# Two-layer block on one core: the feed-forward phase reordered across batches, its bias and residual summed by transfers, all loops written out

## The edit

All loops over batches, in both phases and on every engine, become straight code with constant semaphore values. In the feed-forward phase the next batch's tokens are held in a second buffer, their statistics are taken one batch earlier, and their transposes and the first product (four slices of three matmuls) stand between h tiles 5 to 12 of the current batch (10 to 17 in batch 0). The output tiles of a batch stand behind the third h tile of the next one. `y` is no longer added by GpSimd: one transfer sets it to b2 in all rows, and a second one adds the batch's tokens into it. The matmul that spread b2 over all partitions, and its copy, are gone. Cut to its core:

```diff
@@ -357,12 +357,10 @@
                 return splits(AHEAD) + sofar
             return splits(AHEAD) + splits(USES["first"]) + (b - 1) * splits(USES["mid"]) + sofar
 
-        def steps(eng, step):
-
+        def unrolled(step):
             step(0, "first")
-            with eng.Fori(0, (B - 2) // 2) as pair:
-                step(pair * 2 + 1, "mid", 1)
-                step(pair * 2 + 2, "mid", 0)
+            for b in range(1, B - 1):
+                step(b, "mid", b % 2)
             step(B - 1, "last")
...
-            steps(sp, step)
+            unrolled(step)
...
-        pT = sb("pT", [P, 2, S], F32R)
+        pT = sb("pT", [P, 2, 2, S], F32R)
...
+        tokens = (kept.vc[:, 0, :, :], kept.vc[:, 1, :, :])
...
+        def turned_at(j):
+            return {(10 if j == 0 else 5) + t: t for t in range(NT)}
+
+        def product_at(j):
+            return {(14 if j == 0 else 9) + k: k for k in range(NK)}
+
+        def normalised_at(j):
+            return {(7 if j == 0 else 1) + t: t for t in range(NT)}
+
+        def is_loaded(b):
+
+            return x_loaded[b % 2], (b + 1) // 2 * (16 * NT)
+
+        STATS_AT = {11 + t: t for t in range(NT)}
+        STATS_FIRST = {2 + t: t for t in range(NT)}
...
-                    for t in range(NT):
-                        sp.wait_ge(y_ready, j * NT + t + 1)
-                        load(j + 1, t)
...
+            def set_bias():
+
+                sp.dma_start(y[:, :, :], kept.b2.rearrange("(a t n) -> a t n", a=1, t=1).to_broadcast([P, NT, D])).then_inc(y_set, 16)
+
+            load(1)
+            set_bias()
+            load(2)
+            for j in range(1, B):
+                if j + 2 < B:
+                    sp.wait_ge(normed, j * NT)
+                    load(j + 2)
+                store(j - 1)
+                set_bias()
+            store(B - 1)
...
-                for t in range(NT):
-                    pool.tensor_tensor(y[:, t, :], xa[:, t, :], b2_all[:, :], ALU.add).then_inc(y_ready, 1)
-                if not last:
-                    rstds(j)
...
+            for j in range(B):
+                pool.wait_ge(y_set, (j + 1) * 16)
+                pool.dma_start(y[:, :, :], x1_dram[j:j + 1, :, :].rearrange("a (t p) d -> p (a t) d", p=P),
+                               accum_op=ALU.add).then_inc(y_ready, 16)
+                if j == 0:
+                    rstds(1)
+                if j + 2 < B:
+                    rstds(j + 2)
...
+                    if not last and m == after:
+                        p_hi(j)
+                if not last and after > NF:
+                    p_hi(j)
...
+            def result_tile(j, t):
+                if j:
+                    dve.wait_ge(stored, j * (16 * NT))
+                dve.wait_ge(gen_ready, use(j, ("o", t)) + 1)
+                dve.wait_ge(y_ready, (j + 1) * 16)
+                nc.vector.tensor_tensor(result[:, t, :], bank(j, ("o", t))[:, :], y[:, t, :], ALU.add).then_inc(evacuated, 1)
...
+            for j in range(B):
                 tiles = j * NF
+                last = j == B - 1
+                after = max(product_at(j)) + 1
                 for m in range(NF):
                     dve.wait_ge(h_rounded, tiles + m + 1)
                     minus(hT[:, m % RING, 1, :], gelu[:, m % RING, :], hT[:, m % RING, 0, :]).then_inc(h_split, 1)
-                    if not last:
-                        if 4 <= m < 4 + NT:
-                            norm_stats(j, m - 4)
-                        if m == 4 + NT - 1:
-                            mean_and_variance(j)
-                        if 8 < m <= 8 + NT:
-                            normalise(j, m - 9)
-                        if m in T_AT:
-                            tile_lo(j, T_AT[m])
+                    if j and m < 2:
+                        result_tile(j - 1, 2 * m)
+                        result_tile(j - 1, 2 * m + 1)
+                    if last:
+                        continue
+                    if j == 0 and m in STATS_FIRST:
+                        norm_stats(1, STATS_FIRST[m])
+                    if m in normalised_at(j):
+                        normalise(j + 1, normalised_at(j)[m])
+                    if m in turned_at(j):
+                        tile_lo(j, turned_at(j)[m])
+                    if m == after:
+                        p_lo(j)
+                    if j + 2 < B and m in STATS_AT:
+                        norm_stats(j + 2, STATS_AT[m])
+                if not last and after >= NF:
+                    p_lo(j)
...
+            def first_product(j, k):
+
+                if k == 0:
+                    claim(j, "p")
+                    pe.wait_ge(evacuated, use(j, ("x", NT - 1)) + 1)
+                ps = bank(j, "p")
+                for i, i2 in TERMS:
+                    done = nc.tensor.matmul(ps[:, :], u1[:, i, k, :], xnT[:, i2, k, :], start=(k == 0 and (i, i2) == TERMS[0]),
+                                            stop=(k == NK - 1 and (i, i2) == TERMS[-1]))
+                if k == NK - 1:
+                    done.then_inc(gen_ready, 1)
+
+            def outputs(j):
+                pe.wait_ge(q_split, j + 1)
+                for t in range(NT):
+                    ps = claim(j, ("o", t))
+                    for n, (i, i2) in enumerate(TERMS):
+                        done = nc.tensor.matmul(ps[:, :], qT[:, i, t * P:(t + 1) * P], v2[:, i2, :], start=(n == 0), stop=(n == 2))
+                    done.then_inc(gen_ready, 1)
+
-            nc.tensor.matmul(bank(None, False, "b2")[:, :], ones_row[:, :], b2_row[:, :], start=True, stop=True).then_inc(gen_ready, 1)
             for t in range(NT):
                 tile(None, t)
-            first_product(None)
-
-            def step(j, last):
+            for k in range(NK):
+                first_product(None, k)
+            for j in range(B):
                 tiles = j * NF
-
-                pe.wait_ge(evacuated, (use(None, False, "p") if isinstance(j, int) and j == 0 else use(j - 1, False, "p")) + 1)
+                last = j == B - 1
+                pe.wait_ge(evacuated, use(j - 1 if j else None, "p") + 1)
                 for m in range(NF + LAG):
                     if m < NF:
-                        if not (isinstance(j, int) and j == 0 and m < BANKS):
+                        if tiles + m >= BANKS:
                             pe.wait_ge(gelu_done, tiles + m + 1 - BANKS)
-                        summed(h_ps[m % BANKS], [(v1[:, i, m * P:(m + 1) * P], pT[:, i2, :]) for i, i2 in TERMS]).then_inc(h_ready, 1)
+                        for n, (i, i2) in enumerate(TERMS):
+                            done = nc.tensor.matmul(h_ps[m % BANKS][:, :], v1[:, i, m * P:(m + 1) * P], pT[:, j % 2, i2, :],
+                                                    start=(n == 0), stop=(n == 2))
+                        done.then_inc(h_ready, 1)
+                    if j and m == OUT_AT:
+                        outputs(j - 1)
                     if m >= LAG:
                         n = m - LAG
-                        if n == 0 and not (isinstance(j, int) and j == 0):
-                            pe.wait_ge(q_split, j)
                         pe.wait_ge(h_split, tiles + n + 1)
                         for i, (w, a) in enumerate(TERMS):
                             done = nc.tensor.matmul(q_ps[:, :], u2[:, w, n, :], hT[:, n % RING, a, :],
                                                     start=(n == 0 and i == 0), stop=(n == NF - 1 and i == 2))
                         done.then_inc(h_used, 1)
-                    if not last and m in T_AT:
-                        tile(j, T_AT[m])
-                if not last:
-                    first_product(j)
-                pe.wait_ge(q_split, j + 1)
-                for t in range(NT):
-                    ps = claim(j, last, ("o", t))
-                    summed(ps, [(qT[:, i, t * P:(t + 1) * P], v2[:, i2, :]) for i, i2 in TERMS]).then_inc(gen_ready, 1)
-
-            step(0, False)
-            with pe.Fori(1, B - 1) as j:
-                step(j, False)
-            step(B - 1, True)
+                    if not last and m in turned_at(j):
+                        tile(j, turned_at(j)[m])
+                    if not last and m in product_at(j):
+                        first_product(j, product_at(j)[m])
+            outputs(B - 1)
```

More of the change, by code:

```diff
@@ L61, in __init__ @@
         self.xn = sb("xn_first", [P, NT, D])
-        self.b2_row = sb("b2_row", [1, D])
-        self.spare = sb("spare", [P, D])
+        self.spare = sb("spare", [P, 2, D])
         self.vc = sb("vc", [P, 2, NT, D])
@@ L77, in attention_phase @@
 def attention_phase(nc, kept, x, ctx_in, Wq, bq, Wk, bk, Wv, bv, Wo, bo, x1_dram, U1, V1, b1, U2, V2, b2):
+    kept.b2 = b2
     with ExitStack() as ctx:
@@ L422, in step @@
                         sp.dma_start(kept.xa[:, t, :], x1_dram[0:1, t * P:(t + 1) * P, :].rearrange("a p d -> (a p) d")).then_inc(xa_loaded, 16)
```

(148 more changed lines are left out.)

1 line of the change is left out of this document (removed).

## The program it belongs to

```python
x = x + xattn(layernorm(x), ctx, ctx, Wq, bq, Wk, bk, Wv, bv, Wo, bo)   # causal softmax
n = layernorm(x)
P = n @ U1                    # 512 -> 128
H = gelu(P @ V1 + b1)         # 128 -> 2048, tanh approximation
Q = H @ U2                    # 2048 -> 128
return x + Q @ V2 + b2        # 128 -> 512
```

## The kernel as it stood

| What | Value |
|---|---|
| time, median of three runs | 1087.53 us (1085.94 to 1088.76) |
| the profiled execution's own time | 1086.51 us |
| its span in the trace | 1084.7 us |
| TensorE matmul busy | 1019.2 us, 94% of the span |
| VectorE, ScalarE, GpSimd busy | 643.0, 681.2, 531.2 us |
| mean granted TensorE clock | 0.984 |

### Its profile

The page is one execution under the profiler, slowest core; times in us unless marked ns, Lnnn a source line. Parts: engine busy times, 40 slices in busy tenths (PEclk is TensorE's granted clock), DMA queues, the critical chain, the costliest instruction groups (busy, mean ns, idle before and its releaser), DMA issues. The chain is left out here.

```text
span 1084.7 us, 23225 instructions
## 1 busy us (share of the span) xinstructions
PE 1019.2 (94%) x7952; PEld 770.6 (71%) x7952; DVE 643.0 (59%) x1720; ACT 681.2 (63%) x1353; POOL 531.2 (49%) x435
## 2 busy tenths in 40 slices
PE   5899999999998999999899999999677999999998
PEld 4677777777776777777677777776455777777776
DVE  4445556556654655665465566546574777777775
ACT  3457666666765666676566667665544667766665
POOL 1154665576565557656555765666731212222220
PEclk9899999999999999999999999999888999999999
DMA  6300110201111020111102012002402111222211
GB/s 238 111 2 1 40 40 31 89 2 53 66 40 43 31 89 2 50 69 40 43 31 89 2 50 69 2 1 96 120 15 63 59 40 57 77 77 77 77 39 39
DMA packets 33713, 58.58 MB, mean 54 GB/s; under 512 B 5699, under 2 KB 6211, under 8 KB 33477
## 3 DMA queue, kind: packets, MB, share of 16 engines
q1 hardware_dynamic: 33604, 57.17, 15.8%
HBM read 40.39 MB, written 16.78 MB: 53 GB/s over the span
## 5 line engine op out<-in xcount | busy, mean ns | idle before, releaser
L694 DVE CUSTOM_DVE_ANT_0 score_ps<-score_ps,causal_add 128x128 f32<-128x128 f32 (+3 forms) x512 | 234.5, 527 | 103.2 <-PE score_ps L916 102.8
L556 ACT ACTIVATE turned<-ring 128x512 f32<-128x512 f32 (+1 forms) x256 | 135.5, 568 | 221.4 <-PE ring L923 221.2
L471 POOL TENSOR_TENSOR fold<-probs 128x1024 f32<-128x1024 f32 (+1 forms) x126 | 178.7, 1428 | 165.4 <-ACT probs L566 165.1
L566 ACT ACTIVATE probs<-score_ps,shift 128x128 f32<-128x128 f32 (+3 forms) x512 | 234.4, 552 | 4.2 <-DVE shift L694 4.2
L923 PE MATMUL ring<-ident,probs 128*128 128x128 f32 x1280 | 180.8, 278 | 6.9 <-DVE xnT L679 3.9
L923 PEld LDWEIGHTS ring<-ident,probs 128*128 128x128 f32 x1280 | 141.7, 140 | 43.4 <-issue 19.7
L471 POOL TENSOR_TENSOR fold<-fold 128x512 f32<-128x512 f32 (+1 forms) x94 | 137.4, 1462 | 5.4
L685 DVE COPY turned<-ring 128x512 f32<-128x512 f32 (+1 forms) x96 | 62.1, 646 | 119.7 <-PE ring L923 117.9
L1181 DVE TENSOR_TENSOR hT<-gelu,hT 128x512 fp32r<-128x512 f32 x128 | 103.6, 829 | 35.0 <-ACT hT L1165 34.3
L1158 ACT ACTIVATE gelu<-psf,b1c 128x512 f32<-128x512 f32 x128 | 88.3, 690 | 45.0 <-PE psf L1253 42.9
L1289 PE MATMUL psf<-hT,wkT 128*128 128x512 f32 x384 | 110.9, 404 | 4.1 <-DVE hT L1181 3.9
(11 more groups left out here) (125 smaller groups left out, 1372.7 us busy)
## 6 DMA issues: line engine op xcount, KB each, us to landing
vc<-in_ctx_dram SPq DMA_DIRECT2D x8, 1024.0 KB, 5.3
xbuf<-in_x_dram SPq DMA_DIRECT2D x8, 1024.0 KB, 5.4
xres<-in_x_dram SPq DMA_DIRECT2D x8, 1024.0 KB, 5.4
x_scratch<-xres SPq DMA_DIRECT2D x32, 256.0 KB, 2.0
vc<-x_scratch SPq DMA_DIRECT2D x32, 256.0 KB, 2.7
out_dram<-result SPq DMA_DIRECT2D x32, 256.0 KB, 2.2
probs<-in_L_xattn_Wk_dram SPq DMA_DIRECT2D x1, 1024.0 KB, 7.7
probs<-in_L_xattn_Wq_dram SPq DMA_DIRECT2D x1, 1024.0 KB, 7.9
```

What stands on the lines that cost most here:

```text
L471: pool.tensor_tensor(out, in0, in1, ALU.add).then_inc(done, 1)
L556: nc.scalar.activation(turned[:, (slot - 1) % 2, j, 0:width], bank(kind, ("t", slot, j))[:, 0:width], ACT.Copy).then_inc(leaves(kind, ("t" ...
L566: done = nc.scalar.activation(probs[:, par, h, c0:c1], score_ps[:, h, c0:c1], ACT.Exp, scale=-1.0, bias=shift[:, par, h, i:i + 1])
L694: done = nc.vector.tensor_tensor_reduce(out=score_ps[:, h, c0:c1], in0=score_ps[:, h, c0:c1], in1=causal_add[:, S - (c1 - c0):S], scale=1. ...
```

## Expected

The prediction took TensorE to bound both phases, so only its gaps matter; 6 us (returns) + 2 (b2 matmuls) + 11 (batch boundaries) = 19 us off, giving 1068.5 us, between 1059 and 1080.

## Timing with the edit

The edit cost 0.82% of the run time.

The change made the kernel slower: 1095.15 us (median of five runs, 1094.69 to 1097.44) against 1087.57 us for the kernel before, a ratio of 1.0082 (95% interval 1.0069 to 1.0094). The profiled execution took 1095.1 us, its span is 1093.1 us, and the mean granted clock of TensorE is 0.973 instead of 0.984.

The account below looks back on a forecast made before the run.

Parts of the forecast that it names:

- The step that failed: Feed-forward batch boundary: first product ready long before, output matmuls filling the time of the first h tiles; within the 11 us.
- The boundary of the batches: Feed-forward loop: h tiles and the sum for Q wait there; 1.6 us for each of seven boundaries, 11 us off.
- GpSimd's additions were not on this path: Feed-forward batch boundary: GpSimd's adds not on the path, replacing transfers have nearly a whole batch to land; no gain counted.
- The returns of the loops: Attention phase: TensorE waits for its instruction stream at each return of the pair loop; straight code takes 6 us off.
- The matmuls that spread b2: Entry of the feed-forward phase: two matmuls holding TensorE, and the copy behind them, go; 2 us off.
- The rival that was named: Feed-forward batches: VectorE overloaded or accumulating transfer late, output banks hold TensorE 4 us in seven batches, 1097 us; slower 0.06.

## Review

### Why the prediction was wrong

**The main cause.** The time went up because the first product of the next batch was put directly behind the transposes that it needs. TensorE reached it 2.17 us too early in each of seven batches, 15.2 us in all: the last token tile had still to be rounded by ScalarE, which works in order and had the gelu of the newest h tile and the copy of the one before it in front, and then split by VectorE. With the product moved two h tiles back in six of the batches and all the rest of the change kept, the kernel took 1074.74 us instead of 1095.15, 1.1% under the kernel before. About 13 us of that gain are the six waits themselves; the rest is mostly drops of the clock behind them and a shorter end of the batch.

**The step that failed.** The prediction said that the change "has the first product ready long before" the h tiles need it, and counted that as a gain. So it was: no h tile inside the loop waits for the product any more. But its sum has no term for what the product itself waits for at its new place. That wait was put at nothing without a reason, and it measured 2.17 us in each of seven batches. The chain from the transposes over ScalarE and VectorE was in the profile before: the copies and remainders of token tiles took 0.59 and 0.69 us each and stood behind a gelu of 0.69 and a copy of 0.62 us. Four more sums for Q lay between transposes and product before; after the change one h tile and one sum did, 1.40 us at full pace.

**The end of a batch.** A second loss, also without a term in the sum: the statistics of the batch after next, put behind the last h tiles on VectorE, made the last five sums for Q take 5.03 us instead of 3.50 in five batches, 7.7 us. With the statistics two tiles earlier these sums took 3.70 us, though the kernel came down only to 1091.93 us; in its profile the clock fell behind five of the seven waits that were left, instead of two.

**The boundary of the batches: larger than forecast, and in part for another reason.** The prediction took 1.6 us for each of seven boundaries, 11 us, all of it for the new order of work on TensorE. Without its two new waits a batch of the changed kernel would last 29.9 us against 31.9, so the boundary gave 2.0 us, 14 us in all. With the product moved two h tiles back a batch did last 30.8 us, of which 0.95 us was still lost at its end. The losses are 15.2 and 7.7 us and two drops of the clock, 3 us: 26 us, and the gain of 14 leaves 12 of the 13 us that the phase is longer from its first h tile to the end. About 1 us stays unassigned.

The prediction also said that GpSimd's additions were not on this path. The trace of the kernel before shows otherwise (timelines of GpSimd, VectorE and TensorE):

```profile
894.12 5.93 POOL L1127 TENSOR_TENSOR y<-vc,b_all 128x512 f32<-128x512 f32 x4 [16.54 <-DVE result L1236]
896.07 5.74 DVE L1181 TENSOR_TENSOR hT<-gelu,hT 128x512 fp32r<-128x512 f32 x5 [2.03 <-ACT hT L1165]
897.36 0.93 PE L1289 MATMUL psf<-hT,wkT 128*128 128x512 f32 x3 [0.55 <-DVE hT L1181]
```

The first remainders of h of a batch lay beside the additions: five of them took 5.74 us, where 0.69 us each would make 3.4. The first three sums for Q waited for them and started 0.71, 0.14 and 0.19 us later than at full pace, 1.0 us of the 2.5 us that a batch lost (31.9 us less 28.0 for 120 matmuls at full pace and 1.4 for sixteen transposes, four of which put off the next group by 0.36 us). So part of what the boundary gave came from taking the additions off GpSimd; how the 2.0 us divide between that and the order of work no run shows, since none has the old order without the additions.

**The returns of the loops: right in place, 6 us forecast, 4.4 measured.** With nothing but the loops written out the kernel took 1083.01 us against 1087.39 for the kernel before in the same series, and the waits of 3.2 us at each return of the attention loop were gone. In the changed kernel they are gone too, but in its profile the feed-forward phase starts only 3.6 us earlier (815.55 against 819.12 us), where it starts 5.6 us earlier with the loops written out alone. The granted clock is lower in the changed kernel than before the change in the first 130 us (0.93 against 0.96) and from 680 to 790 us (0.93 against 0.97); what lowered it stays open. The Trainium skill, "Runtime: NRT & Kernel Launch", section "Instruction fetch mechanics", says that instructions are fetched strictly ahead in order, and that a taken branch to a place outside what is loaded has to fetch first. The trace agrees for the long loop, whose pass over two batches holds some 4,000 TensorE instructions (1,002 matmuls and as many weight loads in the 110 us of one batch) and cost 3.2 us at each return. The feed-forward loop, 136 matmuls and as many weight loads in a pass, cost nothing: 31.9 us a batch in the loop and 32.0 written out. No run shows what was loaded at either return.

**The matmuls that spread b2: 2 us forecast, 1.0 measured.** From the phase's first matmul to its first h tile it took 10.6 us instead of 11.6. The two matmuls are gone, but the first product behind them ran at a granted clock of 0.66 (820 to 825 us) and took 4.50 us instead of 3.03.

**The rival that was named.** The prediction's way to a slower kernel was VectorE falling behind in the first half of a batch, or a late accumulating transfer, so that the output banks hold TensorE, for 1097 us. The time came near that; the mechanism did not. VectorE waited 0.54 us for ScalarE ahead of the remainders of h beside the transposes, TensorE's only wait ahead of output tiles was 1.4 us for the split Q of the last batch, and no result waited for a transfer. A batch's two transfers, of which the page after shows the time from issue to landing, follow one another and took 9.7 and 9.4 us of a batch of some 33 us:

```profile
y<-in_L_ffn_b_dram SPq DMA_DIRECT2D x8, 1024.0 KB, 9.7
y<-x_scratch POOLq DMA_DIRECT2D x8, 1024.0 KB, 9.4
```

With GpSimd adding again in their place the kernel was slower still, 1106.39 us. The Trainium skill, "SBUF — State Buffer", section "Who interferes with whom", says that a VectorE operation with both inputs in SBUF and a GpSimd operation that reads SBUF contend for a read interface that they share, while transfers do not disturb the compute engines. The traces agree: the remainder of h, which reads two tiles of SBUF, takes 0.69 us beside the transfers and 1.56 to 1.78 us beside GpSimd's additions, although the transfers' share rose from 0.20 to 0.49 between 840 and 1040 us.

### What to carry to other kernels

When work is moved forward to fill a gap, follow its inputs as well as its result: count, in the order of each engine that stands between, what is in front of the last input, and leave at least that much work in between on the engine that waits. A wait inside a steady loop can cost more than its length: behind two of the seven waits here the clock fell, and the batch lost another 1.55 us. Before a reordering is judged a failure, move its one waiting piece by a step or two: here two tiles turned 0.8% slower into 1.1% faster.

### What was not expected of the hardware

A wait of 2.0 us in the middle of dense matmuls was at times followed by the lower level of the clock: behind two of seven such waits in the changed kernel the granted clock fell to 0.50 (1.2 GHz instead of 2.4), and the batch lasted about 1.55 us longer; with the statistics moved, slow matmuls stood behind five of seven, and with GpSimd adding again behind three of seven. With the product moved back, no batch showed it, not even the one batch that kept its wait. Why one wait of the same length is followed by it and the next is not, these runs leave open.
